# All low parts of expert weights on VectorE, none on GpSimd

## What was changed

GpSimd no longer computes any low part of weights, and the semaphore `pool_lo_done` goes. VectorE's `split_low` computes all eight chunks of an expert and signals `w_lo_done` after every odd one; `first_low`, which did this for the first block's expert, goes too, and `split_low(1, 1, j)` stands in its place, eight times instead of five. In VectorE's order for the dense expert, `b2_wide` (the second biases) now stands ahead of `split_hidden(6)` instead of behind it, and the low parts 0 to 5 and `tokens_low` are placed between the splits, with 6 and 7 last.

```diff
 # GpSimd
-            pool.wait_ge(h_split, 1)
-            split_low(1, 1, 0)
             pool.wait_ge(rows_found, 1)
 ...
-            for j in (4, 6):
-                split_low(1, 1, j)
             pool.wait_ge(table_made, 1)
 ...
-            with pool.Fori(0, loops) as i:
-                for u in range(2):
-                    for j in range(0, J, 2):
-                        split_low(2 * i + 2 + u, u, j)
 ...
-            split_low(2 * loops + 2, 0, 0)
-            split_low(2 * loops + 2, 0, 2)
             link(nc.gpsimd.iota(token_i, pattern=[[1, TOK]], base=SPARE, channel_multiplier=0))
             nc.gpsimd.tensor_copy(token_no, token_i).then_inc(ids_made, 1)
-            split_low(2 * loops + 2, 0, 4)
 ...
             fetch_rows(0)
-            split_low(2 * loops + 2, 0, J - 2)
 # VectorE
             def split_low(k, u, j):
-                if j % 2 == 0:
-                    return
                 raw, hi, lo = piece(j)
                 dve.wait_ge(w_hi_done, J * k + j + 1)
-                dve.wait_ge(pool_lo_done, J // 2 * (k - 1) - 1 + (j + 1) // 2)
-                V.tensor_tensor(lo(u), raw, hi(u).bitcast(F32), ALU.subtract).then_inc(w_lo_done, 1)
 ...
+                ins = V.tensor_tensor(lo(u), raw, hi(u).bitcast(F32), ALU.subtract)
+                if j % 2 == 1:
                     ins.then_inc(w_lo_done, 1)
 ...
             make_table()
+            split_low(1, 1, 0)
             split_hidden(4)
 ...
-            first_low(1, 1, signal=False)
+            split_low(1, 1, 1)
             split_hidden(5)
-            first_low(2, 1)
-            split_hidden(6)
+            split_low(1, 1, 2)
             dve.wait_ge(b2_high_done, 1)
 ...
                                    in1=b2_middle, op0=ALU.mult, op1=ALU.add).then_inc(b2_split, 1)
-            first_low(3, 1)
+            split_hidden(6)
+            split_low(1, 1, 3)
             split_hidden(7)
-            first_low(5, 2)
-            first_low(7, 3)
+            split_low(1, 1, 4)
+            split_low(1, 1, 5)
             tokens_low(0, 0)
+            split_low(1, 1, 6)
+            split_low(1, 1, 7)
```

More of the change, by code:

```diff
@@ L337, in build @@
         rows_fetched = [sem(f"rows_fetched_{i}") for i in range(T)]
-        pool_lo_done = sem("pool_lo_done")
         minus_ident_made = sem("minus_ident_made")
```

## What the kernel has to compute

```python
gate_scores = softmax(einsum('btc,ce->bte', x, Wg) + bg)
h = relu(einsum('btc,ech->bteh', x, W1) + b1)          # 8 experts, 256 -> 1024
expert_out = einsum('bteh,ehc->btec', h, W2) + b2      # 1024 -> 256
topk_scores, topk_idx = top_k(gate_scores, 2)
top_probs = softmax(topk_scores)
sel = take_along_axis(expert_out, topk_idx[..., None], axis=2)
out = sum(sel * top_probs[..., None], axis=2)
h = layernorm(h + out)
```

## Baseline

| what | value |
|---|---|
| median of three runs | 362.93 us (362.53 to 364.78) |
| the profiled execution's own time, its span | 362.85 us, 361.1 us |
| busy TensorE, VectorE, ScalarE, GpSimd | 336.4, 269.9, 187.5, 165.1 us |
| chain that ended last, by engine | PE 59%, DVE 25%, issue 5%, ACT 5%, POOL 4% |
| GpSimd `w_lo` 128x512 (page, L1574) | 23 times, mean 1382 ns |
| VectorE `h_lo` 128x256 (page, L2189) | 42 times, mean 731 ns |
| load of weights (page, part 6) | 1024 KB each, median 5.3 us to landing |

### Profiler output for the unedited kernel

One profiled execution on the slowest core, in us unless ns is written; L12 is line 12 of the kernel. 1 busy time (PEld: TensorE's weight loads), 2 busy tenths in 40 slices (PEclk: granted clock), 3 DMA queues, 4 the chain that ended last, 5 costly groups with the idle time before them and its releaser, 6 DMA issues.

```text
span 361.1 us, 6891 instructions
## 1 busy us (share of the span) xinstructions
PE 336.4 (93%) x2245; PEld 299.0 (83%) x2245; DVE 269.9 (75%) x598; ACT 187.5 (52%) x476; POOL 165.1 (46%) x212
## 2 busy tenths in 40 slices
PE   7999999999999999999698888889989999999894
PEld 7898998989888898889455565779988999999794
DVE  3722263787748764685999899868788999998986
ACT  2455655555555565555445223443524777677541
POOL 5542236454645538449510000645632344446854
PEclk9999999999999999999999999999999999999998
DMA  7990041459993000042000007001236375584232
GB/s 293 420 240 13 1 156 55 194 206 219 298 359 125 1 2 3 0 139 95 1 2 1 0 0 233 2 10 49 82 110 243 116 245 193 158 280 145 60 89 73
DMA packets 30574, 44.34 MB, mean 123 GB/s; under 512 B 3944, under 2 KB 25296, under 8 KB 30544
## 3 DMA queue, kind: packets, MB, share of 16 engines
q1 hardware_dynamic: 29584, 41.31, 35.1%
q0 software_dynamic: 960, 2.64, 2.5%
HBM read 33.90 MB, written 10.04 MB: 122 GB/s over the span
## 4 chain that ended last, share of the span: by engine, by line
PE 59%; DVE 25%; issue 5%; ACT 5%; POOL 4%; DMA 1%; DVEq 0%; ACTq 0%; POOLq 0%
PE psum L1110 16%; PE psum L1025 15%; PE psum L1288 5%; PE psum L1273 4%; PE psum L1009 4%; PE psum L1248 4%; PE psum L1234 3%; PE psum L1062 3%; DVE h_lo L2189 3%; DVE h_hi L2187 2%; DVE att_raw L1782 2%; PE psum L953 2%; DVE att_prod L525 2%; DVE w_lo L2172 1%; DMA conv_raw<-in_L_tok_conv_w_dram 1%
## 5 line engine op out<-in xcount | busy, mean ns | idle before, releaser
L1673 DVE TENSOR_TENSOR patch_lo<-psum,patch_hi 126x384 fp32r<-126x384 f32 x72 | 32.0, 486 | 58.2 <-ACT patch_hi L697 57.9
L1025 PE MATMUL psum<-conv_hi,patch_hi 126*128 126x258 f32 x180 | 54.0, 300 | 0.0
L1574 POOL TENSOR_TENSOR w_lo<-w_raw,w_hi 128x512 fp32r<-128x512 f32 x23 | 31.7, 1382 | 45.3 <-ACT w_hi L855 40.9
L1025 PE MATMUL psum<-conv_hi,patch_lo 126*128 126x258 f32 x180 | 51.2, 284 | 0.0
L1025 PE MATMUL psum<-conv_lo,patch_hi 126*128 126x258 f32 x180 | 50.9, 283 | 0.0
L1471 POOL TENSOR_TENSOR redsum<-redsum,cen 128x258 f32<-128x258 f32 x32 | 23.6, 739 | 58.6 <-ACT cen L707 58.4
L1461 POOL TENSOR_TENSOR rs<-ve,minus_half 128x1 f32<-128x1 f32 x15 | 13.6, 905 | 53.2 <-DVE ve L1689 53.1
L707 ACT ACTIVATE cen<-psum 128x258 f32<-128x258 f32 x36 | 14.0, 388 | 39.7 <-PE psum L1025 39.7
L736 ACT ACTIVATE kv<-psum 128x512 f32<-128x512 f32 x36 | 21.6, 600 | 24.9 <-PE psum L1110 24.9
L1025 PEld LDWEIGHTS psum<-conv_lo,patch_hi 126*128 126x128 f32 x180 | 34.2, 190 | 0.0
L1025 PEld LDWEIGHTS psum<-conv_hi,patch_hi 126*128 126x128 f32 x180 | 34.1, 189 | 0.1
(11 more groups left out here) (345 smaller groups left out, 1008.9 us busy)
## 6 DMA issues: line engine op xcount, KB each, us to landing
w_raw<-in_L_ffn_W_dram SPq DMA_DIRECT2D x14, 1024.0 KB, 5.3
lines<-in_x_dram SPq DMA_DIRECT2D x6, 1764.0 KB, 8.2
x_rows<-zeros SPq DMA_DIRECT2D x1, 3770.0 KB, 20.3
y_rows<-zeros SPq DMA_DIRECT2D x1, 3072.0 KB, 23.2
x_block<-x_rows SPq DMA_DIRECT2D x6, 260.0 KB, 4.8
y_rows<-y_block SPq DMA_DIRECT2D x4, 256.0 KB, 5.9
out_dram<-h SPq DMA_DIRECT2D x5, 128.0 KB, 1.7
conv_raw<-in_L_tok_conv_w_dram SPq DMA_DIRECT2D x1, 588.0 KB, 3.9
```

The costliest lines, as they stand in the source:

```text
L1025: last = nc.tensor.matmul(dst, p, w, start=(m == 0), stop=(m == len(passes) - 1))
L1574: nc.gpsimd.tensor_tensor(lo(u), raw, hi(u).bitcast(F32), ALU.subtract).then_inc(pool_lo_done, 1)
L1673: V.tensor_tensor(patch_lo[0:K, t % 2, a:b, :], psum[0:K, PATCH_BANK[(2 * t + g) % 3], 0:(b - a) * P].rearrange("p (k t) -> p k t", t=P), ...
```

## Forecast, written ahead of the run

VectorE and TensorE were taken as limits together in the expert blocks, VectorE swollen by GpSimd's stalls. Gains of 2.4 (middle blocks), 1.4 (before the blocks), 1.4 (first) and 0.8 (last) make 6.0 us: 357.0 us, range 354.5 to 360.5.

## On the chip

The edit saved 1.7% of the run time.

The changed kernel takes 356.45 us (median, 355.19 to 358.02) beside 362.73 us before: 6.3 us less, a ratio of 0.983 with a 95% interval of 0.980 to 0.986. The profiled execution took 355.51 us, with a span of 353.6 us. First some lines of the page of the kernel after the change: span and busy times, the chain that ended last, and VectorE's group of low parts of expert weights.

The account below looks back on a forecast made before the run.

Parts of the forecast that it names:

- The trade: Expert blocks: four stalls of about 0.97 us a block exchanged for four more w_lo; VectorE needs some 10.7 us, below TensorE.
- Middle blocks: Four middle expert blocks: each should take about 12.0 us in place of 12.6, 2.4 us in all.
- The reload of a weight buffer: Expert blocks: four chunks at TensorE's pace, the last low part and 5.3 us of loading make 11 to 12 us, nearly as tight.
- First block: First expert block: TensorE's one wait of about 1.4 us for a stalled h_lo goes.
- last block: Last expert block: perhaps 0.8 us gained.
- The dense part: Before the blocks: without the 2.90 us cast and with second biases earlier, the last chunk's split comes about 1.4 us sooner.
- GpSimd's cast of token numbers: Before the blocks: with GpSimd's iota it now falls beside the last dense split and may take part of the 1.4 us.
- The tail: End of the kernel: its 11 us stay as they are.
- The strongest way to be slower: Blocks: VectorE the true limit, more w_lo and ScalarE's later releases cost 0.4 us a block, about 365 us; slower over 1%: 0.05.
- The sum of 6.0 us: Whole kernel: total gain forecast, 2.4 + 1.4 + 1.4 + 0.8 us.

## Afterwards

### Why the prediction was right

The prediction was 357.0 us, faster; measured were 356.45 us. The main cause of the measured gain is the one that it named: while GpSimd subtracted a weight chunk, VectorE's neighbouring h_lo or h_hi (the subtraction and the cast that make the low and the high part of the hidden values) was held up until GpSimd was done, and in the expert blocks that made VectorE, and behind it TensorE, slower. With VectorE making the low parts itself a block takes 11.72 us in place of 12.61. Shown by runs: with only the blocks changed the kernel took 357.57 us, which is 5.0 of the 6.3 us; and with GpSimd subtracting two tiles that nothing else uses, at the old places and with nobody waiting for it, the changed kernel went back to 361.44 us, a block of 12.64 us and 18.3 us of hold-ups (18.8 before the change), though VectorE had no more work than before and no chunk was handed over.

The Trainium skill says the same on its page "SBUF — State Buffer", section "Who interferes with whom": "A DVE instruction with two SBUF inputs contends with a GpSimd instruction that reads SBUF, not with one that only writes it", and that copies and casts which run in a two-port mode contend with GpSimd, where it makes no such exception. The trace agrees on the first: with GpSimd subtracting, h_lo (two inputs) lasted 1.40 us instead of 0.42; with GpSimd filling a tile in place of each subtraction, h_lo stayed at 0.43 us at most. The second fits the cast h_hi, which rose from 0.29 to 0.66 us in the mean beside the fills; but no row says in which mode a cast ran, only that a cast of 640 columns takes 0.20 us more than one of 256 and an h_lo 0.40 more.

Point by point:

- The trade, eight chunks of a block at 1.26 us and one low part of the next tokens, 10.7 us of VectorE against TensorE's 11.9: right. In a block of 11.97 us VectorE is now busy for 10.84 and TensorE for all of it.
- Middle blocks, 12.0 in place of 12.6 us, 2.4 us over four: too small. Four took 50.44 us before and 46.89 after, 3.55 less. The block came out at TensorE's own pace (11.80 us where the chain was followed), a little under the forecast 11.9 to 12.0. The reload of a weight buffer, which was feared as a second limit of 11 to 12 us, held nothing up: ScalarE's waits in the blocks after the change name TensorE, VectorE and issue, no load.
- First block 1.4 us, last block 0.8 us: the sum was about right and the shares were not. From the first second product of the blocks to the low part of the next block's tokens 7.93 us became 7.11, 0.8 less; from the last such low part to the last second product 17.73 became 16.09, 1.6 less.
- The dense part, 1.4 us given back in full, with the second biases moved ahead as one reason: the size is right where TensorE's clock stays up, the reason only in part. In two kernels with the changed dense part, profiled without a fall of the clock, the stretch from the ranking of the tokens to the blocks took 27.00 and 27.12 us, 28.64 before. But with the biases put back to their old place the kernel took 356.06 us: their move gave nothing measurable, and the stall of the cast (2.90 us before, 2.89 with the blocks alone changed, 0.79 after) was by itself enough of a reason. GpSimd's cast of token numbers, which the prediction thought might take part of the gain, ran beside the cast of 0.79 us and put nothing off: from the ranking to the blocks TensorE no longer waits for VectorE (1.2 us before). In the times this part shows weakly: with it alone changed the kernel took 361.84 us, 0.7 less than before, and the interval holds zero; with the dense part changed and the blocks as slow as before (GpSimd busy with the unused tiles) it took 361.44 us, 1.1 less, and the interval doesn't.
- The tail, unchanged: 10.84 us before and after, from the start of the last second product to the end of the span.
- The strongest way to be slower, VectorE the true limit with four more low parts at 0.69 us: it failed because each of GpSimd's chunks cost VectorE 18.8 / 20 = 0.94 us of waiting, more than the 0.60 us that making the chunk itself takes.

The sum of 6.0 us met the measured 6.3 with a blocks' gain that was forecast 1.2 us too small (4.6, and 5.85 by the trace) and a dense part whose gain of about 1.6 us was partly lost to the clock in the executions where it fell. In the profiled execution after the change the two errors cancel: the blocks gained 1.2 us more than forecast and the dense part 1.2 us less (0.21 in place of 1.4). That the total came so close is in part luck.

### What to carry to other kernels

Work given to GpSimd was not free for VectorE here, and may not be elsewhere: set the time that VectorE's neighbours are held (long mean against median or minimum of one group is the sign) against the time that VectorE would need for the work itself. Here 0.94 us of waiting stood against 0.60 us of work for each chunk, so taking the work back made the busier engine faster. Then look at what bounds next: here TensorE, which waits for VectorE in the blocks only once, for 0.3 us, so that a still faster VectorE would gain next to nothing there.

### What the runs showed of the hardware

Back to back, two subtractions of GpSimd (2.53 us) held one cast of VectorE through both (2.90 us instead of 0.49, and 2.89 in a second kernel): VectorE did not get in between them. And a fill, with a subtraction of one column ahead of it, cost a block as much as a subtraction of the whole chunk (12.77 and 12.64 us), only through other instructions of VectorE.

TensorE's granted clock fell to about half for some 3.5 us early in the dense part in three of the five profiled executions with the changed dense part, and in neither of the two with the old one. TensorE had just waited 1.4 us for VectorE and then worked without a break, in the executions with the fall as in those without. It costs about 1.4 us (28.4 beside 27.0 us). Whether the change makes the fall more frequent stays open: two kernels with the new dense part show none, and profiled executions are too few. The old kernel loses clock too: over whole executions its mean granted clock lay between 0.982 and 1.000 in 25 runs, that of the changed kernel between 0.990 and 0.998 in four, and a mean doesn't say where it fell.
